# The searches of a sorted graph network made in the loop of the first edge stage, one to four groups, instead of in its last six groups

### Which function is being tuned?

```python
def _L0_gnn_ref(x0, edge_index, W1, b1, g1, be1, W2, b2, g2, be2, Wo, bo):
    src, dst = edge_index[0], edge_index[1]
    x_t = _scatter_mean(x0 @ W1 + b1, src, dst, n)        # mean of x_t[src] per dst
    x = relu(_layer_norm(x_t, g1, be1))
    x_t = _scatter_mean(x @ W2 + b2, src, dst, n)
    x = relu(_layer_norm(x + x_t, g2, be2))
    return x @ Wo + bo + x0

def _L1_gnn_ref(x, edge_index, edge_attr, u, batch, W1, b1, gamma, beta, W2, b2):
    e_aggr = segment_sum(edge_attr, col) / maximum(cnt, 1.0)
    h = concatenate([x, e_aggr, u[batch]], axis=1) @ W1 + b1
    h = relu(batch_norm(h, gamma, beta))
    return h @ W2 + b2

x = _layernorm(x + _L0_gnn_ref(x, ...))
x = _layernorm(x + _L1_gnn_ref(x, ...))
```

### What was edited?

LEAD, the number of groups by which the second stage's searches are ahead, goes from 6 to 11, the number of turns of the first stage's loop. Each turn of four groups in the first stage makes one search, spread over its four bodies: row load and comparison at the first, lookup at the second, signs at the third, the small steps at the fourth. The first eleven searches (0 to 10) are made this way, with counters worked out by `searched`; these all use buffer 0 in the loop. The search of group 11 has its row loaded and compared behind the loop, as that of group 6 had before. The second stage makes 38 searches (11 to 48), not 43 (6 to 48), and peels one turn more from its loop. The arithmetic of a search is the same.

```diff
@@ -521,7 +521,9 @@
                                         oob_is_err=False).then_inc(put[b], 16)
 
         SEARCH = 5
-        LEAD = 6
+        LOOPS_A = GROUPS // NB - 1
+        LEAD = LOOPS_A
+        assert LEAD % NB == NB - 1
         look_t = lambda name, shape, dt=f32: [fills.enter_context(nc.sbuf_tensor(f"{name}{b}", shape, dt))
                                               for b in range(NB)]
         srow = look_t("srow", [SROWS, GE], i32)
@@ -543,23 +545,31 @@
             at = j // 2 * 512 + j % 2 * (P + 1)
             return psum[:, at:at + w]
 
-        def load_src_row(sp, n, b, f):
-
-            wait(sp, ge_done, n - NB + 1)
+        def searched(n, b, f):
+
+            if isinstance(n, int) and n < LEAD:
+                return n, 0, n + 1, n
+            before = LEAD // NB + (0 if b == LEAD % NB else 1)
+            used = (f - before) + (LEAD if b == 0 else 0)
+            return n, b, used, max(n - NB + 1, LEAD) if isinstance(n, int) else n - NB + 1
+
+        def load_src_row(sp, n, b, fill, free):
+
+            wait(sp, ge_done, free)
             hold(sp)
             sp.dma_start(srow[b][:, :], src_s[bass.ds(n * GE, GE)].rearrange("(o n) -> o n", o=1)
                          .to_broadcast([SROWS, GE])).then_inc(src_in[b], 16)
 
-        def compare(act, n, b, f):
-
-            act.wait_ge(src_in[b], 16 * f)
-            wait(act, tiles_done, n - NB + 1)
+        def compare(act, n, b, fill, free):
+
+            act.wait_ge(src_in[b], 16 * fill)
+            wait(act, tiles_done, free)
             for c in range(2):
                 last = act.activation(G[b][:, c, :], srow[b][:, :], ACT.Sign, bias=neg_first[:, c:c + 1],
                                       scale=1.0)
             last.then_inc(ge_done, 1)
 
-        def look_up(pe, n, b, f):
+        def look_up(pe, n, b, fill, free):
 
             pe.wait_ge(ge_done, n + 1)
             wait(pe, look, SEARCH * n)
@@ -570,17 +580,17 @@
                                      part[:, c, :], start=(k == 0), stop=(k == 3))
             last.then_inc(tiles_done, 1)
 
-        def signs(act, n, b, f):
+        def signs(act, n, b, fill, free):
 
             act.wait_ge(tiles_done, n + 1)
-            wait(act, look, SEARCH * (n - NB + 1))
+            wait(act, look, SEARCH * free)
             for j in range(TG):
                 last = act.activation(sg[b][:, j, :], tile_of(psV, j, P), ACT.Sign,
                                       bias=src_neg[:, bass.ds(n * TG + j, 1)], scale=1.0,
                                       accum_out=n_sg[b][:, j:j + 1])
             last.then_inc(sg_done, 1)
 
-        def find_sums(dve, n, b, f):
+        def find_sums(dve, n, b, fill, free):
 
             dve.wait_ge(sg_done, n + 1)
             hold(dve)
@@ -593,25 +603,26 @@
                     psV[:, at:at + P + 2:P + 1], ALU.mult, ALU.add)
             last.then_inc(look, 1)
 
-        def find_hits(dve, n, b, f):
+        def find_hits(dve, n, b, fill, free):
             dve.wait_ge(look, SEARCH * n + 1)
             dve.tensor_scalar(hit[b][:, :], odd[b][:, :], 1, None, ALU.bitwise_and).then_inc(look, 1)
 
-        def find_slots(dve, n, b, f):
+        def find_slots(dve, n, b, fill, free):
             dve.wait_ge(look, SEARCH * n + 3)
             dve.scalar_tensor_tensor(slots[b][:, :], slots[b][:, :], from_away[:, :],
                                      hit[b][:, :], ALU.add, ALU.mult).then_inc(look, 1)
 
-        def find_end(dve, n, b, f):
+        def find_end(dve, n, b, fill, free):
             dve.wait_ge(look, SEARCH * n + 4)
             dve.tensor_scalar(x1_idx[:, bass.ds(n * TG, TG)], slots[b][:, :], away[:, :], None,
                               ALU.add).then_inc(look, 1)
 
-        EARLY = GROUPS - LEAD + 1
-
-        def early(n):
-
-            return unit(n - EARLY) if isinstance(n, int) and n >= EARLY else None
+        def early(t, b):
+
+            n, at, f = t
+            if at != b or isinstance(n, int) and n >= NB:
+                return None
+            return searched(0, 0, 1) if isinstance(n, int) else (f - 1, 0, f, f - 1)
 
         last_b, last_f = (GROUPS - 1) % NB, (GROUPS - 1) // NB + 1
         fills_of = lambda b: last_f if b <= last_b else last_f - 1
@@ -686,8 +697,8 @@
                         staged(GROUPS, rows, t, 3)
                         staged(GROUPS, more_rows, t, 3)
                         fill(*t)
-                        if early(t[0]):
-                            load_src_row(sp, *early(t[0]))
+                        if early(t, 0):
+                            load_src_row(sp, *early(t, 0))
                         staged(GROUPS, store, t, -2)
                     assert GROUPS // 2 + 1 >= FILL_A
                     for n in range(3):
@@ -699,10 +710,9 @@
                         for k in range(6):
                             sp.dma_start(to[k:k + 1, :], parts[:, k % 3, :]).then_inc(b_spread, 16)
                     pipeline(sp, GROUPS, body)
-                    load_src_row(sp, *early(GROUPS))
+                    load_src_row(sp, *searched(*unit(LEAD)))
                     for n in range(GROUPS - 2, GROUPS):
                         store(*unit(n))
-                    load_src_row(sp, *unit(LEAD))
                     for b in range(NB):
                         sp.wait_ge(kept[b], 16 * fills_of(b))
 
@@ -741,12 +751,11 @@
                     def body(t):
                         staged(GROUPS, sums, t, 1)
                         product(*t)
-                        if early(t[0]):
-                            look_up(pe, *early(t[0]))
+                        if early(t, 1):
+                            look_up(pe, *early(t, 1))
                     sums(*unit(0))
                     pe.wait_ge(b_spread, 16 * 12)
                     pipeline(pe, GROUPS, body)
-                    look_up(pe, *early(GROUPS))
 
                 @block.scalar
                 def _(act):
@@ -772,9 +781,10 @@
                         staged(GROUPS, root, t, -1)
                         staged(GROUPS, norm, t, -1)
                         staged(GROUPS, relu, t, -2)
-                        if early(t[0]):
-                            compare(act, *early(t[0]))
-                            signs(act, *early(t[0]))
+                        if early(t, 0):
+                            compare(act, *early(t, 0))
+                        if early(t, 2):
+                            signs(act, *early(t, 2))
 
                     def indices(n, b, f):
                         copy_idx(act, src_idx, idx, gat, idx_copied, n, b, f)
@@ -785,9 +795,7 @@
                     norm(*unit(GROUPS - 1))
                     for n in range(GROUPS - 2, GROUPS):
                         relu(*unit(n))
-                    compare(act, *early(GROUPS))
-                    signs(act, *early(GROUPS))
-                    compare(act, *unit(LEAD))
+                    compare(act, *searched(*unit(LEAD)))
 
                 @block.vector
                 def _(dve):
@@ -835,9 +843,9 @@
                         dve.scalar_tensor_tensor(nmr[b][:, :], mv[b][:, :, 0], -1.0, r[b][:, :], ALU.mult,
                                                  ALU.mult).then_inc(r_done, 1)
 
-                    def find(n, b, f):
+                    def find(*search):
                         for step in (find_sums, find_hits, find_slots, find_end):
-                            step(dve, n, b, f)
+                            step(dve, *search)
 
                     def body(t):
                         chain(*t)
@@ -847,8 +855,8 @@
                         staged(GROUPS, scale_z, t, -2)
                         staged(GROUPS, rstd, t, -1)
                         staged(GROUPS, shift_z, t, -2)
-                        if early(t[0]) and early(t[0])[0]:
-                            find(*early(t[0] - 1))
+                        if early(t, 3):
+                            find(*early(t, 3))
                     pipeline(dve, GROUPS, body)
                     stats(*unit(GROUPS - 1))
                     for step in (moments, variance, rstd):
@@ -856,8 +864,6 @@
                     for n in range(GROUPS - 2, GROUPS):
                         scale_z(*unit(n))
                         shift_z(*unit(n))
-                    for n in range(GROUPS - 1, GROUPS + 1):
-                        find(*early(n))
 
 
         with ExitStack() as st:
@@ -943,10 +949,10 @@
                                          .to_broadcast([3, GE])).then_inc(more_in[b], 16)
                     def body(t):
                         staged(GROUPS, loads, t, 3)
-                        staged(GROUPS, lambda *m: load_src_row(sp, *m), t, LEAD + 1)
+                        staged(GROUPS, lambda *m: load_src_row(sp, *searched(*m)), t, LEAD + 1)
                     for n in range(3):
                         loads(*unit(n))
-                    pipeline(sp, GROUPS, body, peel=2)
+                    pipeline(sp, GROUPS, body, peel=3)
 
```

(22 more changed lines are left out.)

### Where does the old version spend its time?

The page is one execution under the profiler, slowest core; times in us unless marked ns, Lnnn a source line. Parts: engine busy times, 40 slices in busy tenths (PEclk is TensorE's granted clock), DMA queues, the critical chain, the costliest instruction groups (busy, mean ns, idle before and its releaser), DMA issues. The chain is left out here.

```text
span 1674.1 us, 37733 instructions
## 1 busy us (share of the span) xinstructions
PE 1395.7 (83%) x9169; PEld 1230.2 (73%) x9169; DVE 1266.5 (76%) x4825; ACT 1114.2 (67%) x3112; POOL 704.2 (42%) x687
## 2 busy tenths in 40 slices
PE   1788887668888788888846888869999999999998
PEld 0555565457766676677745766759999999999998
DVE  4677776546567756757738999939999999999997
ACT  0344443646666756757637999917888888888887
POOL 2777776067677767767750000002222222222221
PEclk9999999997889958969967999969999999999999
DMA  2788888254444434434319999734444444444441
GB/s 63 251 286 306 300 300 287 63 142 127 123 130 131 131 102 128 135 119 130 109 51 380 345 348 348 263 128 172 175 177 177 176 176 176 176 176 176 176 177 60
DMA packets 185176, 309.58 MB, mean 185 GB/s; under 512 B 48236, under 2 KB 116708, under 8 KB 182162
## 3 DMA queue, kind: packets, MB, share of 16 engines
q1 hardware_dynamic: 150508, 239.02, 41.8%
q0 software_dynamic: 21952, 43.39, 8.7%
q10 hardware_dynamic: 12666, 26.61, 4.1%
HBM read 207.79 MB, written 106.16 MB: 188 GB/s over the span
## 5 line engine op out<-in xcount | busy, mean ns | idle before, releaser
L1492 POOL TENSOR_TENSOR hb_d<-F_d,c_bc 128x640 f32<-128x640 f32 (+1 forms) x79 | 121.4, 1537 | 664.4 <-DVE F_d L1606 664.4
L507 POOL DMA_INDIRECT xg_b<-x_by_slot,idx_b x196 | 187.7, 958 | 134.1 <-ACT idx_b L499 67.4
L507 POOL DMA_INDIRECT xg_a<-in_x,idx_a x196 | 195.5, 997 | 72.5 <-issue 56.1
L519 POOL DMA_INDIRECT y_e_by_node<-ye_b,pidx_b x196 | 195.5, 997 | 65.9 <-issue 63.8
L1552 ACT ACTIVATE aH_d<-psH_d,bn_shift,bn_scale 128x320 f32<-128x320 f32 x314 | 182.4, 614 | 60.9 <-ACT o_d L1575 36.8
L1336 PE MATMUL psG<-H_c 128*128 128x225 f32 (+1 forms) x782 | 171.2, 366 | 57.3 <-ACT H_c L1307 57.3
L1336 PEld LDWEIGHTS psG<-H_c 128*128 128x128 f32 (+1 forms) x782 | 143.9, 192 | 84.6 <-ACT H_c L1307 55.2
L1534 PE MATMUL psO_d<-v,aH_d 128*128 128x128 f32 x1564 | 193.7, 279 | 1.1 <-ACT aH_d L1552 1.1
L1534 PEld LDWEIGHTS psO_d<-v,aH_d 128*128 128x128 f32 x1564 | 189.0, 191 | 1.6 <-issue 1.2
L1575 ACT ACTIVATE o_d<-v_d,nmr_d,r_d 128x128 f32<-128x128 f32 x391 | 159.3, 482 | 40.9 <-DVE nmr_d L1648 40.9
L1307 ACT ACTIVATE H_c<-H_c,h_s,h_r 128x128 f32<-128x128 f32 x391 | 158.5, 481 | 0.0
(11 more groups left out here) (221 smaller groups left out, 3879.3 us busy)
## 6 DMA issues: line engine op xcount, KB each, us to landing
y_e_by_node<-fill_ye SPq DMA_DIRECT2D x23, 1904.0 KB
F_c<-y_e_by_node SPq DMA_DIRECT2D x78, 560.0 KB, 4.9
F_d<-y_e_by_node SPq DMA_DIRECT2D x78, 560.0 KB, 4.0
xb_c<-in_x SPq DMA_DIRECT2D x78, 320.0 KB, 3.7
xb_d<-in_x SPq DMA_DIRECT2D x78, 320.0 KB, 2.8
out<-o_d ACTq DMA_DIRECT2D x78, 320.0 KB, 2.2
x_by_slot<-x_a SPq DMA_DIRECT2D x49, 256.0 KB, 5.6
x1r_b<-x_by_slot SPq DMA_DIRECT2D x49, 256.0 KB
```

The source lines that it names most:

```text
L507: pool.indirect_dma_start(rows[b][:, j, :], None, table, bass.IndirectOffsetOnAxis(ap=idx[b][:, j:j + 1], axis=0)).then_inc(gat[b], 16)
L519: pool.indirect_dma_start(table, bass.IndirectOffsetOnAxis(ap=idx[b][:, j:j + 1], axis=0), rows[b][:, j, :], None, bounds_check=top, oob_i ...
L1492: pool.tensor_tensor(hb[b][0:pr, 0:rr, :], F[b][0:pr, 0:rr, 0:D], bc(c2_bc[0:pr, :], pr, rr), ALU.add).then_inc(hb_done, 1)
```

### What were the times without the change?

| what | value |
|---|---|
| median of 3 runs | 1687.3 us (1683.73 to 1694.85) |
| the profiled execution, its own time | 1676.21 us |
| span of its profile | 1674.1 us |
| TensorE busy | 1395.7 us (83%) |
| VectorE busy | 1266.5 us (76%) |
| ScalarE busy | 1114.2 us (67%) |
| GpSimd busy | 704.2 us (42%) |
| mean granted TensorE clock | 0.929 |

### Faster or slower?

New time over old: 1.0205, so slower.

The changed kernel took 1721.41 us (median of four executions, 1717.45 to 1725.44), the kernel before 1685.51 us (1681.52 to 1694.85): the ratio is 1.0205 with a 95% interval of 1.0154 to 1.0255. The medians stand 36 us apart, the profiled executions 47 us (1723.21 and 1676.21 us), since the profiled one of the kernel before was a quick one; their spans, 1721.4 and 1674.1 us, are divided here.

What follows compares the result with a forecast made beforehand. GpSimd was taken to pace the first edge stage, and its transfers nearly the second; 26 us (first stage's end) + 4 (second stage) - 21 (loop) made 9 us faster than 1687.3: 1678 us, range 1659 to 1694.

Steps and rivals of the forecast that it cites:

- the step that failed: Second edge stage: 10.4 us a group set against 10 us for GpSimd's eight transfers; five fewer searches give back 3 to 4 us.
- priced a search at 0.7 us: Second edge stage: each of the five searches dropped from 43 was taken to save some 0.7 us.
- The five searches fewer: Second edge stage: five of its 43 searches go, giving back 3 to 4 us, entered in the sum as 4.
- a shorter queue: First stage's loop: might save 0.5 us of each 23 us turn; ten turns were then put at 24 us.
- the 3 us that the last groups were to win back: First stage: its last five groups, without searches, recover about 3 of the 24 us that ten turns cost.
- The prediction's way to the slower side: First stage's loop: row lands later in a longer queue, turn 24.5 us, ten turns cost 43 against 30 gained, 1700 us.
- The hand-made schedule: First stage's loop, one turn stepped through: comparison over at 12.4 us, lookup 14.1, products 18.7 and 23.3; about 23 us, not 20.2.
- the searches gone from behind the last gather: First stage's end: six searches removed, so the second stage could start near 307 us, not 333.3; 26 us gained.
- the estimate of 16 to 18 us: First stage's end: time left after the last gather for the last group's landing, transposes, product, norm, relu and store.

### Why was the prediction wrong?

The main cause of the slowdown is the second edge stage, which was forecast to gain 4 us and lost 33 of the 47 us between the two profiled executions: TensorE spent 248 us of groups 0 to 39 at 1.2 GHz (55%), before 160 us (38%), with the same matmuls. The median executions are 36 us apart. The lead of the searches alone, raised from 6 to 11 with nothing moved into the first stage's loop, gave 461 us in place of 418 there and 1735.6 us in all. The other 13 us are the first stage, where a row load behind a table fill cost 36 us in the loop (and 2 us ahead of it) and the shorter end gave 25 back.

**What bounds the second stage: the step that failed.** The prediction set that stage's 10.4 us a group beside the 10 that GpSimd needs for its eight transfers, took it to be paced by GpSimd, and priced a search at 0.7 us, for which it shows no row (the gap is 0.4 us a group). TensorE's clock has no term in its sum. The trace of before shows another limit: GpSimd waited 24 us in groups 0 to 39 for ScalarE's copies of indices, and a group took 9.3 us while 2.4 GHz was granted and 14.7 us at 1.2 GHz. With those two and the shares, the kernel before comes to 417.8 x (0.62/9.3 + 0.38/14.7) = 38.7 groups and the changed one to 451.9 x (0.45/9.3 + 0.55/14.8) = 38.7, where there are 39. The 88 us more at the low clock are worth 88 x (1 - 9.3/14.7) = 32 of the 34 us. The page has 0.83 for this stretch before, which would be 34% at the low clock; but its first 16.9 us lie before the first clock record, and matmuls took as long there as at the low clock. That GpSimd is the next limit is true: with the changed kernel's signs moved behind the ReLU (below) it waited 1.5 us for those copies, and the groups took 9.9 us each. The clock's cost could have been read beforehand, since the page's clock line went between 0.5 and 0.9 through this stage; that the change would move it could not be read from any row.

**Where the clock falls.** In both kernels it falls just behind the wait, mostly of 1.9 to 2.0 us, that TensorE has in each group for ScalarE's ReLU, ahead of which ScalarE makes the four signs of a search; 12 of 36 such waits between the fourth and the fortieth scan are followed by a fall, in both. TensorE's timeline of the kernel before, and of the changed kernel:

```profile
512.78 0.61 PE L1021 MATMUL psX_b<-ident,n_b 128*128 128x128 f32 x4
515.31 1.16 PE L1028 MATMUL psY_b<-wo,x2T_b 128*128 128x128 f32 x8 [1.93 <-ACT x2T_b L1059]
...
522.01 0.61 PE L1021 MATMUL psX_b<-ident,n_b 128*128 128x128 f32 x4
524.64 1.63 PE L1028 MATMUL psY_b<-wo,x2T_b 128*128 128x128 f32 x8 [2.02 <-ACT x2T_b L1059]
```

```profile
606.74 0.61 PE L1027 MATMUL psX_b<-ident,n_b 128*128 128x128 f32 x4
609.35 1.16 PE L1034 MATMUL psY_b<-wo,x2T_b 128*128 128x128 f32 x8 [2.00 <-ACT x2T_b L1065]
...
616.05 0.61 PE L1027 MATMUL psX_b<-ident,n_b 128*128 128x128 f32 x4
618.66 1.77 PE L1034 MATMUL psY_b<-wo,x2T_b 128*128 128x128 f32 x8 [2.00 <-ACT x2T_b L1065]
...
630.46 1.06 PE L1027 MATMUL psX_b<-ident,n_b 128*128 128x128 f32 x4
633.12 2.08 PE L1034 MATMUL psY_b<-wo,x2T_b 128*128 128x128 f32 x8 [1.59 <-ACT x2T_b L1065]
```

In the nine kernels with the signs in front, all 114 falls between the fourth and the fortieth scan lie between 0.4 us ahead of the start of that product and 1.9 us behind it (counted in the traces). Eight products that take 1.16 us take 1.6 to 1.8 us where the clock goes down in them, and 2.08 at the low clock. What differs between the kernels is how long the clock stays down. Two courses follow: 12.0, 9.5, 9.5 us for three groups, with 6.8 us at the low clock (most of the kernel before), or 12.4, 14.5, 11.6, 9.3 us for four, with 27.3 us at it (most of the changed one). That is 10.3 or 12.0 us a group. With the signs moved behind the ReLU in the changed kernel the wait fell to 0.9 to 1.5 us, no fall lay at it any more, the time at the low clock fell from 248 to 109 us, the stretch to 385.1 us and the kernel to 1665.7 us, with the same lead and the same first stage. By estimate, 20 to 30 of those 67 us are the shorter group itself and the rest the clock. The seven falls that were left each lay within 2 us of another wait of TensorE's, of 2.4 to 3.3 us, so the clock went down at waits in this kernel too.

**Why a long lead takes the slow course stays open in part.** Leads of 6 and 7 gave 409 to 428 us in groups 0 to 39, leads of 10 and 11 gave 444 to 469 us in five kernels, with the searches in the first stage's loop or in front of its end (all that kept the signs where they were); one turn more of peeling in the second stage, at lead 6, changed nothing in the total (1682.8 us). With the lead alone raised to 10 or 11, and in the changed kernel, TensorE's step from transposition to the product behind the ReLU is 2.61 to 2.68 us in all four bodies of the loop, at 6 and 7 it is 2.53 to 2.58 in two or three. One wait more on ScalarE at lead 6, which made that step some 0.05 us longer in two of four bodies, took the kernel before to 458.4 and 1719.9 us: so little suffices. But one wait less in the changed kernel, with the step at 2.53 to 2.60 us in all four bodies, brought only 8 us (443.9, in one trace), so this step does not seem to be all that the lead does.

**The five searches fewer.** Forecast 3 to 4 us; the last nine scan intervals gave 1.1. Five groups without a search ran at 7.3 us each (36.3 us, before 51.7). Then TensorE waited 3.3 us (until 855.71 us), the clock fell at 854.5 us and stayed down for 27.3 us, and the last four groups took 43.4 us, not 29.1. That GpSimd's transfers could not follow seven-microsecond groups is likely, as ScalarE waited 6.9 us for its scatters there, but no run tested it.

**The first stage's loop: the right mechanism, mis-sized.** The prediction said that the row load queues behind the fill and its comparison starts 8.1 us later, that ScalarE waits for it in order, and that a turn of four groups takes 23 us in place of 20.2. The comparison came after 8.0 to 8.4 us, and a turn took 24.6 us in place of 21.0: ten turns cost 36 us (246.0 against 210.0), where 24 were forecast (28, less about 4 for a shorter queue), before the 3 us that the last groups were to win back. The prediction's way to the slower side, a turn of 24.5 us, is what came here; it would have given 1700 us, and the rest up to 1721 is the second stage. The hand-made schedule left out VectorE: in each turn one scan comes 5.9 us behind the last, not 4.4, after the search's five small steps, and TensorE waits for it (11.1 us in ten waits between 60 and 250 us); this part is only read from the trace. With the row issued ahead of the fill and the turn's other loads the same loop, with all its search work, took 204.7 us, those waits fell to 2.4 us in four, and the kernel took 1696.8 us; so VectorE's part came with the late row and not by itself. The Trainium skill, "DMA: Bandwidth & Descriptors", section "Queues, rings and completion order", states that on each DMA engine descriptors are consumed in ring order; the 4.6 to 5.0 us from load to comparison ahead of the fill and the 8.0 to 8.4 us behind it agree.

**The end of the first stage: near in the sum, by luck in part.** 26 us were forecast for the searches gone from behind the last gather, where 16 to 18 us were to be left, and 3 us for the last five groups. From the end of the last gather to the second stage it was 25.9 us, before 44.1, a gain of 18.2; from the scan of group 44 to the end of that gather 5.5 us, before 12.7, a gain of 7.2. Together that is 25.5 us, where 29 were forecast: the estimate of 16 to 18 us was too short and the 3 too small.

### What carries over to other kernels?

Where TensorE has a wait of about 2 us in each turn and the clock line changes in a stage, work out its time per turn at both levels first: a change that leaves every instruction count alone can still cost 8% of the stage, and a single profile or one timed variant tells little about such a stage. Look for the small work of another engine that stands ahead of what TensorE waits for, and move it behind; here that was worth 56 us (1721.4 to 1665.7) in the changed kernel; it was not tried in the kernel before. Issue a small load that an engine will soon wait for ahead of a large one, not behind it (25 us here).

### What did the runs show of the hardware that was not expected?

- Before the first record of a change, the page gives the clock as 1.00: so it was for the first stage of the kernel before. But its transpositions took 421 ns (median) there, the same as in the changed kernel, where the windows of 40 us from 80 us on have 0.50 to 0.59. In the changed kernel the transpositions took 272 ns at least (in stretches recorded at 2.4 GHz), in the kernel before never less than 421. So that whole stage ran at 1.2 GHz, as most of the changed kernel's did, and the two mean clocks of the spans (0.929 and 0.816) can't be compared. The same holds for the first 16.9 us of groups 0 to 39 in the kernel before. The Trainium skill, "TensorE: Matmul & The Clock Gate", section "Part 1: The HAM clock gate", says: "the default state is throttled, and activity releases the throttle." The 421 ns agree with its first half; as to the second, in the kernel before TensorE was busy for 34.4 of the 40 us from 200 us on and its transpositions still took 421 ns. Tile psA_a, its MATMUL rows before and after (minimum, median and maximum in ns):

```profile
L726 PE MATMUL psA_a<-ident,xg_a x196: 421/421/478, 40.8 to 307.1; 128*128 128x128 f32 x196
```

```profile
L736 PE MATMUL psA_a<-ident,xg_a x196: 272/421/476, 40.8 to 329.5; 128*128 128x128 f32 x196
```

- The clock fell again and again at waits of 1.5 to 2.1 us, on an engine that was busy for 82% of the stretch (344.57 of 417.8 us).
- A wait that is always met, added on another engine, moved the whole kernel from 1694.1 us (the kernel before, beside it) to 1719.9 us.
- The kernel before alone spread from 1668.3 to 1720.9 us over 19 executions, wider than the whole effect of the change.
